# Twelve half-size loads of the last expert's weights in place of six, in the routed stage of a transformer layer

## The chip, the cores and the metric

The kernel runs on the eight cores of one Trainium2 chip, one sequence of the batch on each core, with no exchange between cores. The metric is the device time of one launch in microseconds, that of the slowest core. Of the engines named below, PE is TensorE (matmuls), DVE VectorE, ACT ScalarE, POOL GpSimd and SP SyncE.

## What is computed

One layer with adaptive normalisation, in float32 at its borders:

```
x : (8, 2048, 1024)             each core takes one of the 8 sequences
h = layernorm(x) * (1+ca) + sa;  x = x + ga * attention(h)     causal, 8 heads, latent K and V
h = layernorm(x) * (1+cb) + sb;  x = x + gb * ffn(h)

ffn(h):  shared = silu(h @ Wsg) * (h @ Wsu) @ Wsd
         top-2 of 8 experts by softmax(h @ Wg)
         routed = sum over the chosen e of p_e * (silu(h @ Wgate[e]) * (h @ Wup[e])) @ Wdown[e]
         D = 1024, hidden H = 512
```

## The kernel before

The order of nearly all work is one list, made by `schedule()`; every engine walks it and issues its own share of each entry. First come attention and the projections, then 16 tiles of 128 rows through the shared expert, then 39 routed tiles (`NR`), each of 128 rows of one expert. The rows that belong to a routed tile are fetched by index, its output rows are added into `y` in HBM by index. The tables of these indices are only known at the end of the shared stage.

Routed tile r is t = 16 + r in the code. `routed_tile(t)` (line 232) lists its entries: gate matmuls of t, transposes of the activation of t-1, up matmuls of t, transposes of the rows of t+1 (`xt`), the gather of t+3 (`gat`), the down matmuls and the output of t-1 (`dn`). On PE a tile is 8 gate, 8 up and 8 down matmuls of 512 columns (line 1102), 8 transposes (line 1091) and 4 (line 1153).

What POOL does of it, all in its program's order, and all on the one queue of DMAs that software on POOL feeds (q0):

- `gather(t)` (line 798): one indirect DMA, 128 rows of 2 KB from `h2_rows` into `xg`, two buffers.
- `add_routed(t)` (line 816): two indirect DMAs with an add, one for each half of the columns, 128 rows of 2 KB each, from `yb` (three buffers) into `y`. As two tiles can hold the same row of `y`, each waits until the same half of the tile before has landed (`d_sc[dch]`). They are called scatters below, the first half s0 and the second s1.
- `weights_last(q)` (line 731), which issues `fetch` (line 728): one load of the last expert, number 7.

SBUF has place for seven experts and the shared one, so expert 7 overwrites the shared expert's weights, and is loaded while the routed tiles run. Its weights are six regions: gate and up in two each (512 rows by 512 columns), down in two (256 rows by 1024 columns). Each is 1 MB of float32 in HBM and 512 KB of bfloat16 in SBUF, converted by the DMA. In the gate and up regions each of the 128 partitions takes four consecutive rows, that is 8 KB in one run in HBM and 4 KB in one run in SBUF; in the down regions each takes two rows of 4 KB that lie apart in HBM.

The loads stand in the list as `("w7", q)`: one behind each second routed tile, from tile 1 to tile 11. On POOL such an entry stands behind the two scatters of the tile before, and ahead of the next tile's gather:

```
    last = [("w7", q) for q in range(6)]
    for t in range(NT, NT + NR):
        s += routed_tile(t)
        if (t - NT) % 2:
            s += last[:1]
            del last[:1]
```

PE waits for all six before the gate matmuls of tile 16 (`gate`, line 1131). `load_place(t)` reads the tile's expert out of a table, so the weights of a matmul stand at a place that a register holds.

Of the kernel before, what the change touches and what calls it, by code (L numbers as in the profile page):

```python
# [29 lines left out]
NT = T // 128  # L30
# [36 lines left out]
def prep_rows(c):  # L67

    s = [("st", i) for i in range(4 * c, 4 * c + 4)] + [("rs", c)]
    return s + [("n1", i) for i in range(4 * c, 4 * c + 4)]  # L70


def prep_turn(c):
    return [("tr", c, q) for q in range(4)]


def prep_project(c):

    s = [("pj", c, 4, k) for k in range(4)] + [("k2", c)]
    s += [("pj", c, 0, k) for k in range(4)] + [("pj", c, 1, k) for k in range(4)] + [("kn", c)]  # L80
    s += [("pj", c, 2, k) for k in range(4)] + [("pj", c, 3, k) for k in range(4)] + [("q2", c)]
    s += [("pj", c, 5, k) for k in range(4)] + [("qn", c)]
    return s
# [8 lines left out]
def post_run(tiles):  # L92

    s = []
    for step in range(2 * len(tiles) + 5):
        for n, i in enumerate(tiles):
            k = step - 2 * n
            if 0 <= k < 5:
                s += post(i)[k]
    return s  # L100
# [13 lines left out]
def weave(main, extra):  # L114

    s, k = [], 0
    for n, x in enumerate(main):
        s.append(x)
        is_open = x[0] == "pj" and x[3] < 3
        while k < len(extra) * (n + 1) // len(main) and not (is_open and extra[k][0] in ("mr", "wo")):  # L120
            s.append(extra[k])
            k += 1
    return s + extra[k:]


def with_weights(s, w):

    return spread(s, w) if w else s
# [5 lines left out]
def loads(pages, half):  # L134

    return [("w", half, k) for k in pages if half or held(k) not in ((E, 4), (E, 5))]


def attention(c):

    s = []
    for u in range(units_to(c), units_to(c + 1)):
        s.append(("u", u))
        for back in (3,):
            v = u - back
            if v >= 0 and UNITS[v][2] == 4 * UNITS[v][0] + 3:
                s.append(("nz", UNITS[v][0], UNITS[v][1]))
    return s
# [26 lines left out]
def merge_early(units, first, n, second):  # L175

    heads = []
    for x in units:
        if x[0] == "u":
            heads.append([x])  # L180
        else:
            heads[-1].append(x)
    cut = sum(len(h) for h in heads[:n])
    return merge(units[:cut], first) + merge(units[cut:], second)
# [58 lines left out]
def schedule():  # L243

    s = [("ml", 0)] + [("lx", i) for i in range(4)] + [("ml", 1)] + [("lx", i) for i in range(4, 8)] + [("ml", 2)] + [("lx", i) for i in range(8, 12)]
    s += [("ml", 3)] + [("lx", i) for i in range(12, 16)] + [("ml", 4), ("ml", 5)]
    s += [("ma", 0, 0), ("wup", 0)] + [("ma", 0, k) for k in range(1, 8)] + [("mc", 0)]
    for dc in range(NDC + 1):
        if dc < NDC:
            s.append(("wqt", dc))  # L250
        if dc:
            s.append(("wqf", dc - 1))
    s += prep_rows(0) + [("ma", 1, k) for k in range(8)] + [("mc", 1)]
    sums = [[("ma", m, k) for k in range(8)] for m in range(6)]
    rows = [[("mr", m, 0), ("mr", m, 1)] for m in range(6)]
    fold = [("wo", g, d) for g in range(2) for d in range(2)]
    s += prep_turn(0) + weave(prep_project(0), prep_rows(1))
    s += prep_turn(1) + prep_project(1)[:5]


    f = weave(weave(prep_project(1)[5:], sums[2]), prep_rows(2))
    f = with_weights(f, [("lwo", h) for h in range(8)] + loads((15, 16, 17), UPP))
    s += merge_early(attention(0), f, 11, with_weights(rows[2] + fold, loads((16, 17), LOW)))

    f = weave(weave(prep_turn(2) + prep_project(2), sums[3] + rows[3]), prep_rows(3))
    f = with_weights(f, loads((18, 19), LOW) + loads((8, 9), LOW))
    s += merge_early(attention(1), f, 21, with_weights(sums[4] + rows[4], loads((10, 11), LOW)))

    f = weave(prep_turn(3) + prep_project(3), sums[5] + rows[5])
    f = with_weights(f, loads((12, 13, 14, 15), LOW) + loads((20, 21), LOW))  # L270
    f += [("ldx", 0), ("ldx", 1)] + with_weights(post_run(range(0, 3)), loads((22, 23), LOW) + loads((6, 14), UPP))
    s += merge(attention(2), f)

    f = with_weights(post_run(range(3, 12)), loads(range(8), LOW))
    w = [("lws", 0), ("lws", 1)]
    for n in range(8):
        w += [("wsd", n)] + ([("lws", n + 2)] if n < 6 else [])
    f = weave(f, w) + loads((12, 13), UPP) + [("ldx", 14), ("ldx", 15)]
    m = merge(attention(3), f)
    k = m.index(("n", 9)) + 1  # L280
    s += m[:k] + [("lh", 0), ("lh", 1), ("ly", 0), ("ly", 1), ("ly", 2)] + m[k:]
    s += [("pv", NU - 2), ("pv", NU - 1), ("nz", 3, 3), ("tail", 0), ("xt", 0)]
    s += [("lh", 2)] + loads((9, 1, 3, 2), UPP)
    rest = {1: loads((7, 10), UPP), 3: loads((11,), UPP), 5: loads((0, 18), UPP), 7: loads((19, 20), UPP),
            10: loads((21,), UPP), 13: [("s_f", 0)] + loads((4, 5, 22), UPP)}
    sort = {4: [("none", 0), ("none", 0), ("s_a", 0)], 5: [("s_b", 0)], 6: [("s_b", 1)],
            7: [("s_d", 0), ("s_c", 0), ("s_d", 1)], 8: [("s_d", 2)],
            9: [("hot", 0)], 10: [("hot", 1), ("map", 0)], 11: [("hot", 2), ("map", 1)], 12: [("hot", 3), ("map", 2)],
            13: [("none", 0), ("map", 3)]}
    for t in range(NT):  # L290
        s += shared_tile(t, rest.get(t, []), sort.get(t, []))
    s += [("gat", NT), ("gat", NT + 1)] + loads((8, 23), UPP) + [("xt", NT), ("gat", NT + 2)]
    last = [("w7", q) for q in range(6)]
    for t in range(NT, NT + NR):
        s += routed_tile(t)
        if (t - NT) % 2:
            s += last[:1]
            del last[:1]
    s += [("at", NT + NR - 1), ("dn", NT + NR - 1)]
    return s  # L300
# [20 lines left out]
def build_program():  # L321
# [12 lines left out]
    dwdown = nc.dram_tensor("w_down", [E, HE, D], F32, kind="ExternalInput")  # L334
# [30 lines left out]
    with ctx:  # L365
# [3 lines left out]
        def sem(name):  # L369
            return ctx.enter_context(nc.semaphore(name))  # L370
# [14 lines left out]
        def w_region(r):  # L385
            o = SLOT_ELEMS * (r // 6)
            return w_q[r % 6][:, o:o + 4 * HE]
# [134 lines left out]
        d_ws, d_w7 = sem("d_ws"), sem("d_w7")  # L522
# [58 lines left out]
        with nc.Block() as block:  # L581
# [98 lines left out]
            def _(gpsimd):  # L680
# [33 lines left out]
                    gpsimd.tensor_scalar(nb[:, i % 4, :], xr[:, i % NXR, 0:D], st_l[:, i, 2:3], st_l[:, i, 3:4],  # L714
                                         ALU.mult, ALU.add).then_inc(g_n1, 1)

                def fetch(region, e, q):

                    if q < 4:
                        side, src = q // 2, (dwsg, dwsu)[q // 2] if e == E else (dwgate, dwup)[q // 2][e]  # L720
                        rows = src.rearrange("(h p k) n -> h p k n", h=2, k=4)[q % 2]
                        dst = w_region(region).rearrange("p (k n) -> p k n", k=4)
                    else:
                        side = 2
                        rows = dwdown[e].rearrange("(c p) n -> p c n", p=128)[:, 2 * (q % 2):2 * (q % 2) + 2, :]
                        dst = w_region(region).rearrange("p (c n) -> p c n", c=2)
                    done = d_ws if e == E else d_w7 if e == 7 else d_wm[side]
                    gpsimd.dma_start(out=dst, in_=rows).then_inc(done, 16)

                def weights_last(q):  # L730
                    gpsimd.wait_ge(p_dn, 2 * NT)
                    fetch(q, 7, q)

                def weights(half, k):

# [84 lines left out]
                for item in SCHED:  # L820
                    kind, n = item[0], item[1]
# [23 lines left out]
            def _(pe):  # L845
# [277 lines left out]
                def gate(t):  # L1123
                    if t == 0:
                        pe.wait_ge(d_ws, 4 * 16)
                    if t == NT:
                        pe.wait_ge(d_wm[0], 7 * 2 * 16)
                        pe.wait_ge(v_tab, 1)
                    if t == NT + 16:
                        pe.wait_ge(d_w7, 6 * 16)  # L1130
                    if t >= NT:
                        load_place(t)
                    pe.wait_ge(a_xt, t + 1)
                    claim(0)
                    for dc in range(NDC):
                        m = expert_mm(t, ps[0][:, :], xT[t % 2][:, dc, :], dc, dc == 0, dc == NDC - 1)
                    m.then_inc(p_g, 1)
                    freed[0] = (a_silu, t + 1)
# [33 lines left out]
                for item in SCHED:  # L1172
                    kind, n = item[0], item[1]
# [636 lines left out]
```

## Time and profile before

| what | us |
|---|---|
| runs | 757.64, 760.12, 762.09 (median 760.12) |
| the profiled execution | 760.8 |
| its span, core 4, the slowest | 759.2 |
| spans of the eight cores | 748.9 to 759.2 |
| PE busy | 577.9 (76%) |
| POOL busy | 265.0 (35%) |
| DMA queue q0, time of its packets | 53.8% of 16 engines' span |

All rows are of one profiled execution, and of core 4 where no other core is named. Times in the rows count from the start of the span in microseconds. An engine is counted as busy with arithmetic, and POOL also with the making of its DMAs' descriptors. "Idle before" is the time in which the engine stood before an instruction, and the arrow names what ended it.

### The profile page before, as it was taken

How to read it: one execution, taken by the hardware profiler on the slowest of the kernel's cores; microseconds unless marked ns; L12 is line 12 of the kernel's file. 1: busy time of each engine (PE TensorE's matmuls, PEld its weight loads, DVE VectorE, ACT ScalarE, POOL GpSimd, SP SyncE). 2: the span in 40 equal slices, each digit the busy share in tenths (PEclk: the TensorE clock that was granted, in tenths of full speed). 3: DMA queues.
4: the chain of work that ended last, by engine and by line, in shares of the span. 5: the costliest groups of instructions: out<-in, count | busy, mean ns of one | idle time of the engine just before them, and what ended most of it. 6: DMA issues, size and time to landing. Idle time of an engine off the chain costs nothing.

```text
span 759.2 us, 14526 instructions; the slowest of 8 cores (748.9 to 759.2 us)
## 1 busy us (share of the span) xinstructions
PE 577.9 (76%) x4067; PEld 276.6 (36%) x4067; DVE 383.9 (51%) x588; ACT 318.9 (42%) x428; POOL 265.0 (35%) x248
## 2 busy tenths in 40 slices
PE   0428566876886777677589998899778999999980
PEld 0425332322222322223255454454334554445430
DVE  4555397765446778874745664233223333333330
ACT  0252353765777477783235332233222333333320
POOL 3000534070000112222100253166646666667634
PEclk9957795996899799997989999899988999999996
DMA  9999659999921979789978989789987888888876
GB/s 219 232 305 330 130 132 209 237 245 212 231 99 32 237 193 256 205 270 241 184 194 200 231 223 223 205 137 144 159 126 119 124 128 129 129 128 130 110 93 87
DMA packets 51176, 137.04 MB, mean 180 GB/s; under 512 B 6912, under 2 KB 7392, under 8 KB 51104
## 3 DMA queue, kind: packets, MB, share of 16 engines
q0 software_dynamic: 26752, 62.42, 53.8%
q1 hardware_dynamic: 23040, 73.41, 29.9%
q8 instruction: 42, 0.69, 0.4%
q10 hardware_dynamic: 1312, 0.28, 0.2%
q14 instruction: 30, 0.25, 0.1%
HBM read 128.47 MB, written 39.32 MB: 221 GB/s over the span
## 4 chain that ended last, share of the span: by engine, by line
PE 35%; DMA 27%; issue 14%; DVE 11%; ACT 8%; POOL 1%; SPq 1%; ACTq 1%; DVEq 0%; POOLq 0%
DMA y<-yb,idx_s 16%; PE sp L1102 7%; PE sp L1098 5%; ACT pT L1691 5%; DMA xg<-h_rows,idx_g 4%; PE ps L1102 4%; DMA wm<-wmod 3%; PE sp L992 3%; PE ps L1098 3%; PE ps L1016 2%; DVE acc L1249 2%; PE ps L1091 2%; PE ps L947 2%; DMA identb<-c_identb 2%; DMA h_rows<-h2o 2%
## 5 line engine op out<-in xcount | busy, mean ns | idle before, releaser
L1691 ACT ACTIVATE pT<-sp 128x1024 bf16<-128x1024 f32 (+3 forms) x160 | 133.5, 894 | 69.9 <-PE sp L999 43.7
L816 POOL DMA_INDIRECT y<-yb,idx_s x78 | 123.1, 1578 | 90.3 <-DMA y<-yb,idx_s 55.1
L1102 PE MATMUL sp<-w_q,xT 128*128 x624 | 150.6, 385 | 5.0 <-issue 3.2
L1526 DVE TENSOR_TENSOR act_s<-sp,silu_s 128x512 bf16<-128x512 f32 x55 | 38.0, 692 | 156.7 <-PE sp L1102 121.1
L1724 ACT COPY xT<-ps 128x1024 bf16<-128x1024 bf16 x55 | 55.5, 1010 | 104.1 <-PE ps L1091 100.1
L1738 ACT ACTIVATE silu_s<-sp 128x512 bf16<-128x512 f32 x55 | 32.8, 597 | 146.4 <-PE sp L1102 108.9
L1102 PEld LDWEIGHTS sp<-w_q,xT 128*128 128x128 bf16 x624 | 60.1, 99 | 74.8 <-issue 22.2
L1545 DVE SCALAR_TENSOR_TENSOR yb<-ps,w_slot,gbv 128x512 f32<-128x512 f32 x78 | 58.6, 751 | 50.0 <-PE ps L1102 43.3
L1102 PE MATMUL ps<-w_q,actT 128*128 x312 | 78.4, 397 | 1.1 <-ACT actT L1730 1.1
L992 PE MATMUL sp<-q_aug,k_aug 64*128 64x512 bf16 (+3 forms) x320 | 55.0, 377 | 28.2 <-ACT pT L1691 27.5
L707 POOL TENSOR_TENSOR st_mv<-st_mv,lane_c 128x1 f32<-128x1 f32 x16 | 8.9, 556 | 184.6 <-DVE st_mv L1379 184.6
L1098 PE MATMUL sp<-w_q,xT 128*128 128x512 bf16 x256 | 62.1, 386 | 4.3 <-ACT xT L1724 4.1
L1249 DVE SCALAR_TENSOR_TENSOR acc<-wm,c_si,acc 128x1024 f32<-128x1024 f32 x42 | 55.5, 1322 | 10.8 <-DMA wm<-wmod 7.3
L1091 PE MATMUL ps<-identb,xg 128*128 128x128 bf16 x408 | 32.3, 224 | 31.6 <-DMA xg<-h_rows,idx_g 22.2
L798 POOL DMA_INDIRECT xg<-h_rows,idx_g x39 | 39.7, 1018 | 35.6 <-issue 24.6
L1016 PE MATMUL ps<-pT,onesb 128*32 128x512 bf16 (+3 forms) x320 | 48.0, 384 | 0.0
L1016 PE MATMUL ps<-pT,va 128*32 128x512 bf16 (+3 forms) x320 | 48.0, 384 | 0.0
L698 POOL TENSOR_TENSOR st_l<-st_l,lane_c 128x4 f32<-128x4 f32 x4 | 6.1, 1515 | 116.7 <-DVE st_l L1302 116.7
L1091 PEld LDWEIGHTS ps<-identb,xg 128*128 128x128 bf16 x408 | 28.6, 115 | 45.6 <-issue 36.7
L1102 PEld LDWEIGHTS ps<-w_q,actT 128*128 128x128 bf16 x312 | 30.0, 101 | 31.6 <-issue 5.8
L992 PEld LDWEIGHTS sp<-q_aug,k_aug 64*128 64x128 bf16 x320 | 15.8, 95 | 70.1 <-issue 68.6
L1098 PEld LDWEIGHTS sp<-w_q,xT 128*128 128x128 bf16 x256 | 23.9, 99 | 32.2 <-issue 8.5
(207 smaller groups left out, 787.3 us busy)
## 6 DMA issues: line engine op xcount, KB each, us to landing
wm<-wmod SPq DMA_DIRECT2D x48, 512.0 KB, 16.8
xr<-x SPq DMA_DIRECT2D x16, 512.0 KB, 20.1
w_q<-w_up POOLq DMA_DIRECT2D x16, 512.0 KB, 13.1
w_q<-w_down POOLq DMA_DIRECT2D x16, 512.0 KB
w_q<-w_gate POOLq DMA_DIRECT2D x16, 512.0 KB, 11.3
xw<-x SPq DMA_DIRECT2D x16, 512.0 KB, 8.9
y<-xw SPq DMA_DIRECT2D x16, 512.0 KB, 7.5
yb<-y SPq DMA_DIRECT2D x12, 512.0 KB, 6.4
```

The source lines that it names most:

```text
L798: gpsimd.indirect_dma_start(xg[:, t % 2, :], None, d_h2[:, :], bass.IndirectOffsetOnAxis(ap=idx_g[:, r:r + 1], axis=0)).then_inc(d_xg[t % ...
L816: gpsimd.indirect_dma_start(dy_half[:, :], bass.IndirectOffsetOnAxis(ap=idx_s[:, dch, r:r + 1], axis=0), yb[:, r % 3, cols], None, compute ...
L992: last[v] = pe.matmul(sp[v % 2][:, hh, 0:w], k_aug[rows, 128 * j:128 * (j + 1)], q_aug[rows, c % 2, q0:q0 + w], start=True, stop=True)
L1016: t = pe.matmul(ps[zb][32 * n:32 * (n + 1), o:o + w], lhsT, pT[:, u % 4, n % 2, 0:w], start=(j == 0), stop=(j == 4 * c + 3), skip_group_ch ...
L1091: m = pe.transpose(psb[4][:, 128 * dc:128 * (dc + 1)], every_fourth(rows, dc), identb[:])
L1098: return pe.matmul(dst, lhsT, w_of(k, E), start=start, stop=stop)
L1102: m = pe.matmul(dst, lhsT, w_q[k // 4][:, bass.ds(o, HE)], start=start, stop=stop)
L1249: t = vec.scalar_tensor_tensor(acc[m][:], wm[:, k, 0:D], c_si32[:, k:k + 1], acc[m][:], ALU.mult, ALU.add)
L1526: vec.tensor_tensor(act_s[:], ps[1][:, :], silu_s[:], ALU.mult).then_inc(v_act, 1)
L1545: vec.scalar_tensor_tensor(yb[:, r % 3, cols], ps[6 + dch][:, :], w_slot[:, r:r + 1], gbv[:, cols], ALU.mult, ALU.mult).then_inc(v_y, 1)
L1691: act.activation(pT[:, u % 4, :, 0:w], sp[u % 2][:, :, 0:w], ACT.Exp).then_inc(a_exp, 1)
L1724: act.copy(xT[t % 2][:].rearrange("p a b -> p (a b)"), psb[4]).then_inc(a_xt, 1)
```

## The change

Each of the six loads is cut in two. The gate and up regions are cut by rows of the weights, two of the four rows of each partition in a load: 4 KB in one run in HBM, 2 KB in SBUF. The down regions are cut into their two rows: 4 KB and 2 KB. The twelve loads stand in the list one behind each of the routed tiles 1 to 12. The wait of PE before tile 16 counts twelve.

```
-    last = [("w7", q) for q in range(6)]
+    last = [("w7", n) for n in range(12)]
     for t in range(NT, NT + NR):
         s += routed_tile(t)
-        if (t - NT) % 2:
+        if t > NT:
             s += last[:1]
             del last[:1]
...
-                def fetch(region, e, q):
+                def fetch(region, e, q, part=slice(0, 4)):
...
                     if q < 4:
                         side, src = q // 2, (dwsg, dwsu)[q // 2] if e == E else (dwgate, dwup)[q // 2][e]
-                        rows = src.rearrange("(h p k) n -> h p k n", h=2, k=4)[q % 2]
-                        dst = w_region(region).rearrange("p (k n) -> p k n", k=4)
+                        rows = src.rearrange("(h p k) n -> h p k n", h=2, k=4)[q % 2][:, part, :]
+                        dst = w_region(region).rearrange("p (k n) -> p k n", k=4)[:, part, :]
                     else:
                         side = 2
-                        rows = dwdown[e].rearrange("(c p) n -> p c n", p=128)[:, 2 * (q % 2):2 * (q % 2) + 2, :]
-                        dst = w_region(region).rearrange("p (c n) -> p c n", c=2)
+                        cs = slice(part.start // 2, part.stop // 2)
+                        rows = dwdown[e].rearrange("(c p) n -> p c n", p=128)[:, 2 * (q % 2):2 * (q % 2) + 2, :][:, cs, :]
+                        dst = w_region(region).rearrange("p (c n) -> p c n", c=2)[:, cs, :]
...
-                def weights_last(q):
+                def weights_last(n):
                     gpsimd.wait_ge(p_dn, 2 * NT)
-                    fetch(q, 7, q)
+                    fetch(n // 2, 7, n // 2, slice(2 * (n % 2), 2 * (n % 2) + 2))
...
                     if t == NT + 16:
-                        pe.wait_ge(d_w7, 6 * 16)
+                        pe.wait_ge(d_w7, 12 * 16)
```

## Rows read from the trace of the kernel before

**Rows 1.** The slowest core, from the view of the cores.
```profile
core 4: 759.2 us, clock 0.905
```

**Rows 2.** The chain of work that ended last, by line, from 480 to 760 us.
```profile
by line: DMA y<-yb,idx_s 42.9%; PE sp L1102 18.2%; issue 10.8%; PE ps L1102 10.0%; DMA xg<-h_rows,idx_g 6.8%; PE ps L1091 2.5%; POOL y L816 2.2%; POOL w_q L728 1.4%; PE ps L1153 1.3%; PE ps L1098 0.6%; DVE yb L1545 0.5%; POOL xg L798 0.5%; 
```

**Rows 3.** Waits from 485 to 590 us: total, times, longest.
```profile
POOL y L816 <- DMA y<-yb,idx_s: 26.0, 9, 6.0
```

**Rows 4.** POOL in order of time: start, duration, instruction, idle before.
```profile
499.46 1.62 POOL L816 DMA_INDIRECT y<-yb,idx_s  x1 [0.57 <-DVE yb L1545]
501.63 1.58 POOL L816 DMA_INDIRECT y<-yb,idx_s  x1 [0.55 <-issue]
503.52 1.02 POOL L798 DMA_INDIRECT xg<-h_rows,idx_g  x1 [0.30 <-issue]
508.27 1.59 POOL L816 DMA_INDIRECT y<-yb,idx_s  x1 [3.73 <-DMA y<-yb,idx_s]
510.17 1.56 POOL L816 DMA_INDIRECT y<-yb,idx_s  x1 [0.30 <-PE ps L1102]
511.14 1.23 POOL L728 DMA_DIRECT2D w_q<-w_gate  x1
512.67 1.04 POOL L798 DMA_INDIRECT xg<-h_rows,idx_g  x1 [0.30 <-issue]
514.06 1.62 POOL L816 DMA_INDIRECT y<-yb,idx_s  x1 [0.35 <-issue]
...
558.95 1.62 POOL L816 DMA_INDIRECT y<-yb,idx_s  x1 [0.91 <-DMA y<-yb,idx_s]
...
570.02 1.59 POOL L816 DMA_INDIRECT y<-yb,idx_s  x1 [5.97 <-DMA y<-yb,idx_s]
...
591.13 1.59 POOL L816 DMA_INDIRECT y<-yb,idx_s  x1 [0.88 <-issue]
...
604.41 1.58 POOL L816 DMA_INDIRECT y<-yb,idx_s  x1 [1.30 <-DMA y<-yb,idx_s]
...
708.79 1.58 POOL L816 DMA_INDIRECT y<-yb,idx_s  x1 [0.45 <-issue]
```

**Rows 5.** Stretches: busy time of each engine, clock, DMA share, GB/s.
```profile
492.50:591.00 98.50, 85.45 (x488) 42.12 (x487) 29.30 (x41) 28.18 (x41) 58.91 (x46) 0.95 0.87 136
605.00:660.00 55.00, 52.99 (x322) 26.86 (x321) 19.36 (x27) 18.23 (x27) 36.92 (x27) 1.00 0.84 126
```

**Rows 6.** DMA busy share (tenths, 40 slices) from 552 to 570 us, then 637 to 644.
```profile
DMA  2100094999928999977899999939979899854312
DMA  3100000968993689979599443379989677985409
```

**Rows 7.** POOL in order of time on core 3, the same columns.
```profile
499.89 1.62 POOL L816 DMA_INDIRECT y<-yb,idx_s  x1 [0.47 <-DVE yb L1545]
...
508.28 1.59 POOL L816 DMA_INDIRECT y<-yb,idx_s  x1 [2.65 <-DMA y<-yb,idx_s]
...
557.17 1.62 POOL L816 DMA_INDIRECT y<-yb,idx_s  x1 [0.34 <-issue]
...
566.03 1.59 POOL L816 DMA_INDIRECT y<-yb,idx_s  x1 [3.09 <-DMA y<-yb,idx_s]
...
586.29 1.59 POOL L816 DMA_INDIRECT y<-yb,idx_s  x1 [0.32 <-issue]
```

**Rows 8.** POOL in order of time on core 7, the same columns.
```profile
504.93 1.62 POOL L816 DMA_INDIRECT y<-yb,idx_s  x1 [2.59 <-DMA y<-yb,idx_s]
...
512.94 1.59 POOL L816 DMA_INDIRECT y<-yb,idx_s  x1 [3.25 <-DMA y<-yb,idx_s]
...
591.67 1.59 POOL L816 DMA_INDIRECT y<-yb,idx_s  x1 [0.99 <-DMA y<-yb,idx_s]
```

**Rows 9.** PE in order of time: the gate matmuls of tile 16.
```profile
593.50 1.89 PE L1102 MATMUL sp<-w_q,xT 128*128 x8
```

**Rows 10.** All loads of `w_q` by `fetch`: time from issue to landing.
```profile
DMA to landing us min/median/max: 5.8/10.5/44.2
```

## The prediction

> **What bounds the kernel now.** I read the cores first: core 4 is the slowest [rows 1]. Then the chain of work that ended last over the routed stage: the reader is to see that the largest part of it, 42.9%, is the landing of scatters, more than either matmul group [rows 2]. The table of waits says the same from POOL's side: in the stretch with the six loads POOL stands 26.0 us for landed scatters [rows 3], and the gathers that PE needs sit behind the scatters in POOL's order. So the routed stage goes as fast as the scatters follow each other, one s0 per tile.
>
> That gives a clock to read. The first scatters (s0) of tiles 1, 2 and 3 start at 499.46, 508.27 and 514.06, that of tile 13 at 591.13 [rows 4]: 12 tiles in 91.7 us, 7.64 each. Once the loads are through, from tile 15 (604.41) to tile 32 (708.79) [rows 4], 17 tiles take 104.4 us, 6.14 each. Twelve tiles at 6.14 are 73.7, so the six loads cost the chain 91.7 - 73.7 = 18.0 us, **3.0 us a load**. The cost comes in alternate tiles: the load at 511.14 goes out behind the scatters of tile 2; s0 of tile 3 starts on time but lands behind it. The load before that one stands behind tile 0: tile 1 to tile 2 took 8.81 us, tile 2 to 3 5.79.
>
> Last I read how full the DMA engines are. The stretch of the loads, 13 tiles long, has a share of 0.87, so 98.5 x 0.13 = 12.8 us idle, 0.98 us a tile. A stretch without loads has 0.84: 55 x 0.16 = 8.8 us, and as 55 / 6.14 is 9.0 tiles, 0.98 us a tile again [rows 5]. The idle time of a tile is the same with and without loads. A load is work added to a queue, not a gap opened in it.
>
> **The change part by part.**
>
> Issues on POOL. Six more. What one costs: from the start of s1 to the start of the gather is 503.52 - 501.63 = 1.89 us without a load and 512.67 - 510.17 = 2.50 with one [rows 4], so 0.61 us. Six are 3.7 us of POOL's time. They lie in front of the next gather and the next s0. What hides them is the wait for the scatter: POOL's own work in a tile is 1.9 + 1.9 + 1.4 us (s0 to s1, s1 to gather, gather to s0) = 5.2, with a load 5.8, below the 6.14 that the scatters need. I cost them at nothing; with the cover gone they cost 3.7.
>
> Work on the DMA engines. The bytes are the same. What changes is the form of the gate and up loads, which go from one run of 4 KB in SBUF per partition to two of 2 KB; the down loads have runs of 2 KB already, in both kernels. The trace has both forms, so the price can be bounded. On core 4 the interval of s0 behind a down load is 570.02 - 558.95 = 11.07 us, behind a gate load 8.81 [rows 4]: at most 2.3 us more per load. On core 3 it is 566.03 - 557.17 = 8.86 us behind a down load and 508.28 - 499.89 = 8.39 behind a gate load [rows 7], 0.5 us more. 11.07 is one interval, with 5.97 us of waiting on POOL in it [rows 4], so I go by core 3; and as 0.5 is a single difference too and the lower end is 0, I take 0.3: four loads (8 halves) by 0.3 = **+1.2 us**, with 0 and 9.0 as ends.
>
> Evening out. This is where a gain can be. The intervals go from about 9 and 6 to two alike. If a half costs half, 1.5 us, nothing is won. What could be won is the standstill of the DMA engines after a loaded tile. There both scatters had waited behind the load, POOL makes descriptors for them one behind the other, and the queue runs dry: from 552 to 570 us the share is near 0 in the second to fifth slice of 0.45 us, about 2 us; in a tile without a load, from 637 to 644, it is near 0 in the second to seventh slice of 0.175 us, about 1.0 us [rows 6]. With half the load in each tile the scatters of a tile stay further apart, and the longer standstill may shrink towards the shorter: between 0 and 1.1 us for each of the six pairs, 0 to 6.6 us. Against the upper end stands that idle time per tile is alike in the two stretches [rows 5], so the tile behind the long standstill has little. I take the middle of the bounds less a little, 0.5 us a pair: **-3.0 us**.
>
> The last load. It moves from behind the scatters of tile 10 to behind those of tile 11. Tile 10's s0 starts at 570.02 [rows 4]; an interval of some 6 us, s1 1.9 us later and another 1.0 put the issue at about 579. PE wants it at 593.50 [rows 9], 14 us later. Loads took 5.8 to 44.2 us to land, median 10.5 [rows 10], with whole sizes. It fits, without much room; a landing of 16 us would cost 2 us. I cost it at nothing. The larger count in PE's wait costs nothing, as the wait stands in the same place.
>
> Sum: 0 + 1.2 - 3.0 = **-1.8 us**. Against the profiled execution's own 760.8 us (span 759.2 and 1.6 around it) that is 759.0; the median of the runs is 760.12, 0.7 lower, and from there it is **758.3**. As the scatters chain to the very end, nothing wins a saved microsecond back or gives it away later.
>
> The Trainium skill, DMA: Bandwidth & Descriptors, section Anatomy of one DMA — SWDGE (gpsimd) path, speaks against the change: it states a fixed cost of about 2.0 us for each DMA of this path. If that were serial for the six additional loads, it would be an estimate of 12 us, and 772.1 us. The rows on POOL show 0.61 us per issue; nothing in the chain waits for the landing of a load before tile 16.
>
> **The rivals.**
>
> Full evening, 753.5 us (-6.6, and smaller runs cost nothing). For it: the load in one piece leaves 3.73 us of waiting on POOL in a single tile, and the standstill of 2 us behind it [rows 4, 6]. Against: core 7 spreads the delay more by itself (its tile 1 to tile 2 takes 512.94 - 504.93 = 8.01 us, where core 4 took 8.81), and needs 86.7 us from tile 1 (504.93) to tile 13 (591.67) [rows 8]; core 3, with the sharpest alternation, needs 586.29 - 499.89 = 86.4 [rows 7]. Less alternation has won nothing there.
>
> No effect, 760.1 us: a half costs the chain just 1.5 us, and the form of the runs nothing. For it speak the same two cores, and the equal idle share.
>
> Slower: the issues on POOL come into the chain, 765.0 us. In each of six more tiles 0.61 us of descriptor making stand ahead of the gather and of s0: +3.7, and +1.2 for the runs. It decides where s0 starts without waiting for its predecessor's landing, as at 514.06 (0.35 us idle, ended by issue alone) [rows 4]; if most of the twelve intervals look like that one, this holds. Against it are the 26.0 us of waiting for landings in the stretch [rows 3].
>
> A half costs as much as a whole: the queue's cost of a load is then a matter of its being there and not of its size, 6 x 3.0 = +18 us, 778.1. Against it: the share of busy DMA does rise with the loads, so most of the 3.0 us is moving of data.
>
> **How the numbers follow.** A measurement of this kernel can tell about 0.5% (3.8 us) from no change. Chances: my forecast 0.42, full evening 0.22, no effect 0.20, POOL's issues 0.12, fixed cost 0.04. Faster by over 0.5%: nearly all of full evening (0.20) and the upper part of my case's bounds (0.09), 0.29. Slower by over 0.5%: three quarters of POOL's case (0.09), the fixed cost (0.04) and the bound of the runs (0.01), 0.14. The rest, 0.57, is within. The range goes from 752 (full evening and 1.5 for its scatter between runs) to 765 (POOL's case); it leaves out the fixed cost and the ends of the runs' bound, and some of full evening, not over 0.2. My case's own range is 755 to 761.5.
>
> **What would show it.** Right: s0 intervals from tile 1 to tile 13 near 7.5 us each, with no alternation, and a sum of 89 to 91 us on core 4's kind of core; twelve loads on POOL, each adding some 0.6 us ahead of a gather; POOL's wait for landings in nearly all of these tiles, shorter each. A sum of 85 or less shows full evening, with the DMA share above 0.9; a sum over 95 with little waiting on POOL shows its issues in the chain, and with long waiting a fixed cost of each load. A wait of PE before tile 16's gate matmuls would show the last load too late. I would be wrong above all if the two kinds of idle time in the queue are not as alike as the two shares make them, since the forecast is a small difference of bounded terms.

## The result, and the profile after

The changed kernel takes 758.71 us (median of 20 runs, 754.81 to 789.91), the kernel before 762.6 in as many runs beside it. The ratio is 0.9955, with a 95% interval of 0.9938 to 0.9972: 3.4 us less, 2.1 to 4.7. A few runs of either kernel, the two longest among them, take some per cent more at a lower granted clock, and the ratio leaves them out, so it is not that of the two medians. That is a small gain, inside the 0.5% by which the prediction told no change from a change; twenty runs of each were enough to see it.

The profiled execution has its slowest core in core 4 again, at 758.4 us. POOL has six more instructions, 254, and is busy for 268.5 us and not 265.0. From the page, its head and its busy line:

```profile
span 758.4 us, 14538 instructions; the slowest of 8 cores (745.7 to 758.4 us)
...
PE 573.4 (76%) x4067; PEld 274.5 (36%) x4067; DVE 382.3 (50%) x588; ACT 318.8 (42%) x428; POOL 268.5 (35%) x254
```

POOL in order of time on core 4, loads and first scatters of some tiles (start, duration, instruction, idle before), beside [rows 4] (L817 here is L816 there):

```profile
503.12 1.61 POOL L817 DMA_INDIRECT y<-yb,idx_s  x1 [0.37 <-issue]
506.21 1.57 POOL L817 DMA_INDIRECT y<-yb,idx_s  x1 [1.48 <-DMA y<-yb,idx_s]
507.22 1.19 POOL L729 DMA_DIRECT2D w_q<-w_gate  x1
508.71 1.04 POOL L799 DMA_INDIRECT xg<-h_rows,idx_g  x1 [0.30 <-issue]
510.35 1.63 POOL L817 DMA_INDIRECT y<-yb,idx_s  x1 [0.60 <-issue]
512.63 1.57 POOL L817 DMA_INDIRECT y<-yb,idx_s  x1 [0.65 <-issue]
513.64 1.20 POOL L729 DMA_DIRECT2D w_q<-w_gate  x1
...
590.49 1.58 POOL L817 DMA_INDIRECT y<-yb,idx_s  x1 [1.97 <-DMA y<-yb,idx_s]
```

The reader is to see three things. Every tile has its load. From s1 to the gather it is 508.71 - 506.21 = 2.50 us, as with a whole gate load before, so a half costs POOL the same 0.61 us. And from tile 1 (503.12) to tile 13 (590.49) it is 87.4 us, 7.28 a tile, where it was 91.7. As means of the eight cores the twelve intervals lie between 6.6 and 7.8 us, where they went from about 8.3 to about 6.4 and back.

The waits on the same core from 485 to 590 us (total, times, longest), beside [rows 3]:

```profile
POOL y L817 <- DMA y<-yb,idx_s: 17.7, 13, 2.8
PE ps L1092 <- DMA xg<-h_rows,idx_g: 6.8, 6, 1.8
```

More waits, and the longest is 2.8 us and not 6.0. The DMA engines from 552 to 570 us, and the same stretch's queue, beside [rows 6]:

```profile
DMA  9999989899999549899464999999346999996989
...
q0 software_dynamic: 1345, 2.75, 101.8%
```

The standstill is gone; the lowest slice has 3 tenths. The second line is a warning for all such shares: packets of one engine overlap, so their times can add up to more than the stretch. A share near 1 says that something was under way all the time, not that nothing more would go through. The stretches, beside [rows 5], of core 4, the first from tile 0 to tile 13:

```profile
497.00:590.50 93.50, 83.73 (x502) 41.32 (x500) 30.03 (x42) 29.20 (x42) 62.52 (x52) 1.00 0.99 146
605.00:660.00 55.00, 53.36 (x325) 27.09 (x323) 19.74 (x27) 18.76 (x27) 37.44 (x28) 1.00 0.84 130
```

The share went from 0.87 to 0.99 in the stretch of the loads; in the one without them it is 0.84 as it was. The chain by line from 480 to 760 us, beside [rows 2]:

```profile
by line: PE sp L1103 27.2%; DMA y<-yb,idx_s 27.1%; PE ps L1103 13.0%; issue 9.0%; DMA xg<-h_rows,idx_g 8.3%; PE ps L1092 4.4%; POOL y L817 2.8%; PE ps L1154 1.7%; DVE yb L1546 1.1%; POOL w_q L729 0.8%; POOLq L581 0.6%; PE ps L1099 0.6%; POO
270 pieces in order of time: start us, us, what
...
510.35 7.88 DMA y<-yb,idx_s
525.72 7.22 DMA y<-yb,idx_s
```

Its longest scatter in this stretch is 7.9 us. Landings of scatters are 27.1% of the chain and were 42.9%; the gate and up matmuls are now as large a part.

### The profile page after: what moved, and what is told of

Read it like the earlier page. It is cut to its first block, busy times and chain, and to the rows that moved or that the text cites. A ratio compares the mean times of both kernels' runs of the same rounds, so it can differ in the third digit from the quotient of the medians.

```text
span 758.4 us, 14538 instructions; the slowest of 8 cores (745.7 to 758.4 us)
## 1 busy us (share of the span) xinstructions
PE 573.4 (76%) x4067; PEld 274.5 (36%) x4067; DVE 382.3 (50%) x588; ACT 318.8 (42%) x428; POOL 268.5 (35%) x254
## 4 chain that ended last, share of the span: by engine, by line
PE 39%; DMA 25%; issue 12%; DVE 11%; ACT 7%; POOL 2%; SPq 1%; ACTq 1%; DVEq 0%; POOLq 0%
PE sp L1103 10%; DMA y<-yb,idx_s 10%; PE sp L1099 5%; PE ps L1103 5%; DMA xg<-h_rows,idx_g 5%; ACT pT L1692 4%; DMA wm<-wmod 3%; PE ps L1099 3%; PE sp L993 3%; PE ps L1092 2%; DMA wsd_in<-w_sd 2%; DVE acc L1250 2%; PE ps L1017 2%; DMA identb<-c_identb 2%; DMA h_rows<-h2o 2%
## 5 line engine op out<-in xcount | busy, mean ns | idle before, releaser
L817 POOL DMA_INDIRECT y<-yb,idx_s x78 | 123.0, 1577 | 81.5 <-DMA y<-yb,idx_s 51.4
L1103 PE MATMUL ps<-w_q,actT 128*128 x312 | 74.7, 383 | 1.1 <-ACT actT L1731 1.1
```

Of the source, the lines that this page charges most:

```text
L817: gpsimd.indirect_dma_start(dy_half[:, :], bass.IndirectOffsetOnAxis(ap=idx_s[:, dch, r:r + 1], axis=0), yb[:, r % 3, cols], None, compute ...
L1103: m = pe.matmul(dst, lhsT, w_q[k // 4][:, bass.ds(o, HE)], start=start, stop=stop)
```

## The measure used for the experiments

Whole-kernel ratios have intervals of about 0.5% to each side on other chips, too wide to tell the variants apart. The stretch from the s0 of tile 1 to that of tile 13 is where the change works; I read it in the profile of each of the eight cores and give the mean. Its spread over cores is 0.8 to 2.2 us, so a mean is good to some 0.3 to 0.8 us. It shifts from one chip or run to another, so only kernels that ran on the same chip are compared closely. "Idle" is the stretch times (1 - DMA share), "packets" the stretch times the share, means of eight cores too. As packets can overlap, the share can pass 1 (1.01 in some of the stretches below), so these two are a way to split the stretch and not a clock of each: what leaves one goes into the other. Whether the first two profiles are of one chip is not known.

```
                                  tiles 1-13   idle  packets   whole kernel against before
at first       before                 88.6      8.0    80.6
               changed                86.0      1.1    84.9    0.9955 [0.9938, 0.9972]
second chip    changed_again          83.2      1.2    82.0    0.9960 [0.9898, 1.0022]
               two_at_old_places      87.1      8.2    78.9    0.9998 [0.9960, 1.0035]
               cut_by_partitions      83.0      2.3    80.7    0.9930 [0.9878, 0.9982]
               behind_the_gather      84.9      4.1    80.8    0.9983 [0.9930, 1.0035]
third chip     no_loads               72.6     10.3    62.3    0.9693 [0.9617, 0.9768]
               whole_behind_1_to_6    84.5      5.0    79.5    0.9961 [0.9904, 1.0017]
               quarters_two_a_tile    84.5      0.8    83.7    0.9958 [0.9922, 0.9994]
fourth chip    before_again           88.0      8.7    79.3    1.0013 [0.9960, 1.0066]
               changed_third          84.2      1.3    82.9    0.9955 [0.9913, 0.9997]
               whole_1_to_6_again     84.7      5.1    79.6    0.9939 [0.9895, 0.9984]
               partitions_again       83.3      1.9    81.4    0.9968 [0.9911, 1.0024]
```

From s0 of tile 16 to s0 of the last tile nothing changed: 135.1 us in before_again and 135.4 in changed_third, means of the eight cores.

The theory after the result was that of **evening**: the gain comes from each tile having a small piece, so that the queue never runs dry. Its rivals were that of **size** (small pieces help wherever they stand) and the **linear** one (a load costs its time wherever it stands, and the difference is the chip's).

## Experiments

**changed_again**, the changed kernel with no edit.

> The changed kernel once more, unaltered, as the measure for the three beside it. Its ratio to the kernel before was 0.9955 (0.9938 to 0.9972); both theories expect that again. The interval from tile 1's first scatter to tile 13's was 88.6 us as a mean of the eight cores before the change and 86.0 after it; I expect 85.5 to 86.5.

It read 83.2 us, 3 below the first profile, and outside what I expected. Its ratio is the same, 0.9960, with an interval that holds 1. So chips or runs shift the stretch by as much as the change does, and the first pair, 88.6 and 86.0, is not a good measure of the gain.

**two_at_old_places**, twelve halves, two at each of the six old places.

```
     for t in range(NT, NT + NR):
         s += routed_tile(t)
-        if t > NT:
-            s += last[:1]
-            del last[:1]
+        if (t - NT) % 2:
+            s += last[:2]
+            del last[:2]
```

> The twelve halves go out two by two behind every second tile, where the whole loads stood. Evening theory (the gain comes from having a piece in each tile): the gain is gone and the issues are there, 88.6 to 90 us from tile 1 to tile 13 and a ratio of 1.000 to 1.005. Size theory (smaller pieces let scatters and gathers slip between, wherever they stand): as the changed kernel, 86 us and 0.9955.

87.1 us, 3.9 more than the changed kernel on the same chip, idle 8.2 us as before the change, ratio 0.9998. Core 4's stretch, from tile 1 to 13:

```profile
501.81:587.39 85.58, 75.16 (x449) 37.78 (x448) 27.00 (x37) 25.79 (x38) 56.56 (x47) 0.98 0.94 146
```

and that of changed_again:

```profile
501.79:585.80 84.01, 77.17 (x465) 38.35 (x462) 27.65 (x39) 27.11 (x39) 57.63 (x48) 1.00 1.01 153
```

The same twelve DMAs, a different place, and the gain is gone. The theory of size falls. The stretch is 1 us below the kernel before's 88.0 and 88.6, and not above it as I had expected; but no profile of the kernel before is from this chip, so this says only that six more issues cost no more than chips differ by.

**cut_by_partitions**, the gate and up regions halved into 64 partitions each, with one run of 4 KB in SBUF, and not into two of the four rows of all 128.

```
-                        rows = src.rearrange("(h p k) n -> h p k n", h=2, k=4)[q % 2][:, part, :]
-                        dst = w_region(region).rearrange("p (k n) -> p k n", k=4)[:, part, :]
+                        ps_ = slice(32 * part.start, 32 * part.stop)
+                        rows = src.rearrange("(h p k) n -> h p k n", h=2, k=4)[q % 2][ps_]
+                        dst = w_region(region).rearrange("p (k n) -> p k n", k=4)[ps_]
```

> As the changed kernel, but the gate and up loads are halved by partitions (64 partitions with runs of 4 KB in SBUF) and not by rows (128 partitions with runs of 2 KB). Run-form theory (the predicted +1.2 us for shorter runs is real): 0.3 us less for each of the four regions, about 1 us less than the changed kernel, 85 us from tile 1 to 13. No cost of form: equal to the changed kernel within 0.5 us in that interval.

83.0 us against 83.2: no difference in the stretch. The packets took 80.7 us of engine time and not 82.0, 1.3 less.

**partitions_again**, the same kernel on the chip of before_again and changed_third.

> Halves cut by partitions once more. The form of the runs showed in the time of the packets (1.3 us less in the stretch than the changed kernel) but not in the stretch itself (83.0 and 83.2 us). I expect that again: packet time 1 to 1.5 us less, stretch equal within 1 us, ratio equal to the changed kernel within 0.3%.

83.3 against 84.2 us, packets 81.4 against 82.9, 1.5 less. So the packets take 1.3 and 1.5 us more with the shorter runs, twice; in the stretch it is 0.2 and 0.9, not more than the means can be off by. Nor is the figure of the packets a clean price: the idle time was 1.1 and 0.6 us less with the shorter runs in the same pairs, and two_at_old_places, which has the shorter runs too, took only 78.9 us of packets. Packet time also goes up with how closely the queue is filled.

**behind_the_gather**, each half issued behind the gather of its tile and ahead of the scatters.

```
-        s += routed_tile(t)
-        if t > NT:
-            s += last[:1]
+        tile = routed_tile(t)
+        if t > NT and last:
+            k = [x[0] for x in tile].index("gat") + 1
+            tile = tile[:k] + last[:1] + tile[k:]
             del last[:1]
+        s += tile
```

> As the changed kernel, but each half is issued behind the gather and ahead of the scatters of the same entry, not behind the scatters and ahead of the next gather. If PE's waits for gathers (6.8 us from 485 to 590 on core 4 of the changed kernel) are what the loads still cost, they go and the interval falls by 1 to 3 us. If the chain of scatters is all that counts, the piece stands ahead of a scatter in either case and nothing changes (within 0.5 us), or it delays s0 by the 0.6 us of its issue in each tile where s0 did not wait, up to 3 us more.

84.9 us, 1.7 more than the changed kernel on that chip, and idle 4.1 and not 1.2. PE's wait for gathers was 5.0 us against 3.9 (means of the cores): it did not go away; that it was what was left to win is wrong. A load directly ahead of s0 looks like the worse place: the idle time is clearly larger, while 1.7 us is less than twice what the two means together can be off by. The first of these halves goes out ahead of tile 0's s0, so it lies before the stretch, and the 1.7 us is if anything too small.

**no_loads**. Leaves out the loads of the last expert, so its tiles use the weights that lie in its place.

```
-    last = [("w7", n) for n in range(12)]
+    last = []
...
                     if t == NT + 16:
-                        pe.wait_ge(d_w7, 12 * 16)
+                        pass
```

> The last expert's weights are not loaded at all, so its tiles are computed with the shared expert's weights. It shows all that the loads cost. From the intervals of core 4 I put six whole loads at 18.0 us; the mean of the eight cores gives 88.6 - 12 x 6.1 = 15 us. If the loads cost their chain time to the end: 13 to 18 us less than the kernel before, ratio 0.977 to 0.983. If part of it is given back later (PE or another stage takes over as the bound), less, 5 to 12 us.

72.6 us, 6.05 a tile. No profile of the kernel before is from this chip; taking 88.0 or 88.6 from the others, six whole loads cost 15.4 to 16.0 us or 2.6 to 2.7 each as a mean of the cores; core 4's 3.0 was high. The whole kernel, in four runs, is 0.9693 of before, 18 to 29 us less; that is just outside the 0.977 to 0.983 that I expected, and more than the stretch. Some of it lies behind tile 13: from tile 1's s0 to the last scatter it is 226.6 us against 244.3 in before_again, 17.7 less. These are of two chips, and where the rest lies is open. Core 4's stretch:

```profile
495.62:567.26 71.64, 70.85 (x427) 36.45 (x433) 26.35 (x37) 25.03 (x36) 49.83 (x37) 1.00 0.87 132
```

PE is busy for 70.85 of 71.64 us. Without loads the tiles are as fast as PE, and the scatters keep pace: the 6.14 that I called the pace of the scatters is near PE's own. (The mean of the eight cores is 71.7 us busy of 72.6.)

**whole_behind_1_to_6**, the kernel before with its whole loads behind tiles 1 to 6.

```
-        if (t - NT) % 2:
+        if t > NT:
             s += last[:1]
             del last[:1]
```

> The six whole loads of before, but one behind each of the tiles 1 to 6, none behind 7 to 12. Linear theory (a load costs its 2.5 to 3 us wherever it stands): as the kernel before, 88.6 us from tile 1 to 13, ratio 1.000. Evening theory (what counts is that a tile carries no more than its idle time can take in): each of six tiles carries a whole load and none is light, so no more is absorbed than before; 88 to 90 us and 1.000 to 1.002. If only the alternation costs (two scatters bunched behind a load, light tile behind it), then dense loads gain as the halves do: 86 us.

84.5 us, like the changed kernel on the other chips. As that was the third of my cases and there was no profile of the kernel before on that chip, it was run again.

**whole_1_to_6_again**.

> Whole loads behind tiles 1 to 6 once more, now beside a profile of the kernel before. It read 84.5 us on another chip, as if it was the alternation that costs. If that holds: 2.5 to 4.5 us below the kernel before, with loaded intervals of about 8.1 us and unloaded ones of about 6.0 (in the kernel before the unloaded ones in between read 6.6). Linear theory: equal to the kernel before within 1 us, and the 84.5 was the chip.

84.7 us, 3.3 less than the kernel before beside it, ratio 0.9939 (0.9895 to 0.9984). The intervals of s0 from tile 1 on, means of eight cores, show where that is:

```
                     1-2 2-3 3-4 4-5 5-6 6-7 7-8 8-9 9-10 10-11 11-12 12-13
no_loads             6.0 6.0 6.0 6.5 5.8 6.3 5.9 6.1  6.3   5.8   6.1   5.8
before_again         8.3 6.5 8.4 6.6 7.9 6.7 8.1 6.6  8.5   6.3   8.5   5.6
whole_1_to_6_again   8.2 7.7 8.0 8.9 7.5 8.4 6.1 5.8  6.0   5.9   6.0   6.0
changed_third        7.0 7.4 7.2 6.9 6.6 7.6 7.0 7.2  6.8   6.9   6.9   6.5
```

In the kernel before the loaded intervals have a mean of 8.3 us and the unloaded ones between them 6.4; with the loads in one block they are 8.1 and 6.0. Of the 3.3 us some 2.4 lie in the unloaded tiles (6 x 0.4) and 1.0 in the loaded ones. So the light intervals of the kernel before are longer than they need be. That is against evening as I had it: nothing was evened out here over the twelve tiles. The linear theory, which expected no difference, falls too. POOL's rows on core 4 of this run, first scatters behind loads:

```profile
508.88 1.63 POOL L816 DMA_INDIRECT y<-yb,idx_s  x1 [1.39 <-DMA y<-yb,idx_s]
510.93 1.58 POOL L816 DMA_INDIRECT y<-yb,idx_s  x1 [0.42 <-PE ps L1102]
511.94 1.20 POOL L728 DMA_DIRECT2D w_q<-w_up  x1
...
516.23 1.60 POOL L816 DMA_INDIRECT y<-yb,idx_s  x1 [1.75 <-DMA y<-yb,idx_s]
```

and on core 4 of before_again:

```profile
512.77 1.59 POOL L816 DMA_INDIRECT y<-yb,idx_s  x1 [2.51 <-DMA y<-yb,idx_s]
514.66 1.57 POOL L816 DMA_INDIRECT y<-yb,idx_s  x1 [0.30 <-issue]
515.65 1.22 POOL L728 DMA_DIRECT2D w_q<-w_gate  x1
```

The traces show what bounds the two kinds of interval. Three of before_again on core 4, from one s0 to the next, light (tile 6 to 7), loaded and light (the columns are those of [rows 5]):

```profile
541.73:548.36 6.63, 6.15 (x38) 3.06 (x37) 2.39 (x4) 2.09 (x3) 4.83 (x4) 1.00 0.81 83
548.36:556.53 8.17, 6.03 (x36) 2.96 (x35) 2.12 (x4) 2.08 (x3) 4.23 (x4) 0.95 1.03 199
556.53:562.99 6.46, 6.41 (x33) 3.02 (x33) 1.76 (x3) 1.26 (x3) 5.02 (x4) 0.80 0.76 99
```

As means of the eight cores, the loaded intervals have a DMA share of 0.96 to 1.02, and behind the first of them PE stands for 1.2 to 2.3 us in each. The light ones have a share of 0.72 to 0.83, and PE stands for 0.3 us at most. So the queue bounds a loaded interval, and PE or POOL's own order a light one; 8.3 of the 8.7 us of idle DMA time lie in the six light intervals. That is what a half in each interval fills.

For the 0.4 us by which a light interval is too long, two causes can be seen, and no run tells them apart. First, the issue of the next load stands in it: in the five light intervals up to tile 11, s1 to gather takes 2.57 us and the interval 6.5, and s0 had waited for a landing in only 7 of 40 cases (five intervals on eight cores); from tile 12 to 13, where no load is issued, it is 1.85 and 5.6. In whole_1_to_6_again no light interval has an issue, and in the loaded ones that have it POOL waits for landings anyway. Second, the granted clock of PE: it is 0.94 as a mean of these six intervals and 0.99 in the six of whole_1_to_6_again, where 1.00 is the higher of its two levels, and PE had stood idle in the loaded interval before. On core 4 above it is 0.80 in the last one, and PE is busy for nearly all of it.

**quarters_two_a_tile**, each half cut again into 64 partitions each, both behind the same tile.

```
-    last = [("w7", n) for n in range(12)]
+    last = [("w7", n) for n in range(24)]
...
-            s += last[:1]
-            del last[:1]
+            s += last[:2]
+            del last[:2]
...
-                    fetch(n // 2, 7, n // 2, slice(2 * (n % 2), 2 * (n % 2) + 2))
+                    h, b = n // 2, n % 2
+                    fetch(h // 2, 7, h // 2, slice(2 * (h % 2), 2 * (h % 2) + 2), slice(64 * b, 64 * b + 64))
```

> As the changed kernel, each half cut again by partitions and both quarters issued one behind the other behind the same tile: the same bytes in the same places, twelve more issues. If POOL's issues are hidden by the wait for the scatters: within 0.5 us of the changed kernel. If they come into the chain: 12 x 0.6 = 7 us more, a ratio of 1.005. A fixed cost of each load in the queue would show as well, with POOL waiting longer for landings and not less.

84.5 us, between the changed kernel's readings on other chips (83.2, 84.2, 86.0). Core 4's stretch and wait:

```profile
502.81:585.52 82.71, 75.14 (x449) 37.89 (x457) 27.00 (x37) 26.49 (x39) 64.38 (x58) 1.00 0.99 152
```

```profile
POOL y L818 <- DMA y<-yb,idx_s: 3.7, 3, 1.8
```

POOL is busy 64.4 us of 82.7, and stands only 3.7 us for landings. Twelve more issues took the place of waiting. As means of the eight cores the wait is 6.0 us, and 10.7 to 16.2 in the three profiles of the changed kernel. No changed kernel ran beside it, but whole_behind_1_to_6 did, at 84.5 us, and on the fourth chip the same kernel read 84.7 beside the changed kernel's 84.2: that puts the twelve more issues at some 0.5 us, within what the means can be off by. Nothing shows of a fixed cost of each load in the queue. The Trainium skill, DMA: Bandwidth & Descriptors, section Anatomy of one DMA — SWDGE (gpsimd) path, states about 2.0 us a DMA; an estimate for twelve more, if they stood behind one another, is 24 us. The stretch does not have it, at 84.5 us against 84.2. The same section of the Trainium skill puts most of this time down to the wait until a DMA is known to have landed, and in this kernel nobody waits for these before tile 16.

**before_again** and **changed_third**, both unaltered, side by side.

> The kernel before, unaltered. The stretch from tile 1 to tile 13 has read 88.6 us (mean of the eight cores) in the only profile of it, and that of the changed kernel 86.0 and, on the chip of the first four experiments, 83.2. If chips differ and not kernels, this reads 3 us less than 88.6 with the changed kernel 3 us below it again; if the gain is real in this stretch, 86 to 89 us here and 2.5 to 4 us more than the changed kernel beside it. DMA idle in the stretch 7 to 9 us. Ratio 1.000.

> The changed kernel, unaltered, on the same chip as the kernel before. Evening theory: 2.5 to 4 us less from tile 1 to 13 than the kernel before, DMA idle 1 to 2 us and not 8. Ratio 0.994 to 0.997.

88.0 and 84.2 us, idle 8.7 and 1.3, ratios 1.0013 and 0.9955. Core 4 of before_again from tile 1 to 13:

```profile
505.43:592.70 87.27, 74.94 (x427) 36.91 (x434) 26.32 (x36) 25.03 (x36) 54.04 (x41) 0.96 0.93 144
```

and of changed_third:

```profile
500.77:584.05 83.28, 77.35 (x459) 38.77 (x466) 28.54 (x40) 27.11 (x39) 57.62 (x47) 1.00 1.01 155
```

The gain is in this stretch, -3.8 us, and the ratio's 3.4 us of the whole kernel agrees with it. The DMA engines' idle time fell by 7.4 us; 3.6 of that came back as longer packet time, of which up to 1.5 go with the shorter runs. PE's busy time is not what changed: it is 78.6 us of the stretch in before_again and 78.5 in changed_third, means of the eight cores. None of the variants is clearly faster than the changed kernel: the two with lower ratios, 0.9930 and 0.9939, had 0.9968 and 0.9961 on another chip, and all their intervals overlap with its.

## Why the prediction came out as it did

It gave 758.3 us, 1.8 below the kernel before, within 0.5%; the kernel gained 3.4 us (2.1 to 4.7), so the direction was right and the forecast was about half of the gain. On core 4 tile 1 to tile 13 took 87.4 us, below the 89 to 91 that its own case expected.

- The chain of scatters as the bound, with the loads as time added to it: shown for the loaded intervals, where the DMA share is about 1. Without loads the stretch is 72.6 us, with them 88. But I read the pace of 6.14 without loads as the scatters' own; PE, busy for 70.85 of 71.64 us without loads, is as much the bound there, and so it is in the light intervals of the kernel before, where it stands for 0.3 us at most as a mean of the cores.
- The size of a load, 3.0 us: 2.6 to 2.7 in the stretch as the mean of the cores. Taking it from the slowest core alone made it too large for the stretch; over the whole kernel, at 18 to 29 us for six, it is 3.0 or more. No term of the sum rests on it.
- POOL's issues at nothing: right within what can be told. Each half costs 0.61 us of POOL as worked out, and twelve still more issues show at some 0.5 us in the stretch, which is not clear of nothing. The reason given, that the wait for the scatter hides them, holds in part: in changed_third an s0 behind a load stood 1.1 us on average, but a landing ended that in 29 of 88 cases (eleven intervals on eight cores), and the making of `yb` on DVE in 33. In the light intervals of the kernel before there was little to hide them, as said above.
- The form of the runs, +1.2 us: on the chain it is 0.2 and 0.9, within what can't be told from nothing; the packets' time differs by 1.3 and 1.5, which is not time of the chain.
- Evening out, -3.0 us: **this is the term that was too small.** The net in the stretch was -3.8 and not -1.8, so evening was 3.8 us if the form cost nothing, and up to 5.3 if the 1.5 us of packet time was all in the chain. In the first case 1.2 of the missing 2.0 us lie in the form's term and 0.8 here; in the second all of it lies here. I held it down because idle time per tile was 0.98 us with and without loads. That argument fails: it compared means, and an equal idle time does not say that it can't be filled. In the kernel before the loaded intervals had next to no idle time and the light ones all of it. With a half in each tile it went from 8.7 to 1.3 us in the stretch. I had expected a share above 0.9 for the case of full evening only, and it came with a gain of half of that case.
- The mechanism of evening, scatters less bunched and the standstill gone: the standstill is gone (rows above against [rows 6]) and the longest wait of POOL went from 6.0 to 2.8 us. But it is not the only way: whole loads in six consecutive tiles gain 3.3 us with 5.1 us left idle. What both have in common is that light intervals with a load's issue in them, each behind a loaded one, are gone. Why those were 0.4 us too long was not tried by itself: the issue, the lower granted clock, and the two scatters bunched 1.9 us apart (512.77 and 514.66) all fit, and none is shown to be the cause.
- The last load in time for tile 16: right. No core of the changed kernel shows PE waiting for a load. On core 4 the last was issued at 579.44, PE began tile 16 at 591.21, and the twelve landings took 5.8 to 8.5 us, so some 3 us were left:

```profile
579.44 1.19 POOL L729 DMA_DIRECT2D w_q<-w_down  x1
591.21 1.89 PE L1103 MATMUL sp<-w_q,xT 128*128 x8 [0.51 <-issue]
DMA to landing us min/median/max: 5.8/7.4/8.5
```

## What to carry to other kernels

Take a background load on a queue that a dependent chain also uses. In this kernel it cost less when it was spread so that each link of the chain (here each tile's scatters) had a piece, and also when it was packed into consecutive links; cutting it in two without moving it won nothing. Ask of each kind of link by itself what bounds it: here the queue was full in one kind and idle in the other, which the mean over both hid. Before costing more DMA issues on the issuing engine, look at how long it waits for landings per link: as long as that covers them they are free. Where the effect is half a per cent, measure the stretch in the trace over all cores and beside a control on the same chip, since here the same kernel's stretch read 83.2, 84.2 and 86.0 us in three profiles.

## What the hardware showed that was not expected

A half-size load takes POOL about as long to issue as a whole gate load (1.19 and 1.23 us), so the issue does not go by bytes alone. The sum of packet times can pass the stretch (q0 at 101.8%), and a share of 0.99 was still no wall: it moved 146 GB/s on core 4 and 155 in changed_third, at the same share within 0.02, and 199 at 1.03 in the loaded interval above. And the place within a tile matters on a queue that is nearly full: a half ahead of s0 left 4.1 us idle and a half behind s1 1.2.
